# Top-2 experts: adding weighted expert outputs to the token rows by indirect transfers, with the final matrix folded into W2

## What was changed

- The final multiplication by Wf is moved ahead of the experts: while the scatter runs, TensorE forms W2 Wf and b2 Wf for each of the 8 experts (W2 now arrives transposed, one expert at a time) and ScalarE copies them to SBUF. The experts' second product then gives rows that only have to be weighed and added.
- Every row of `xs` is 4 words longer: token number, lower weight, difference of the weights, slot of the upper choice. The scatter carries them along; VectorE computes the weights before the scatter instead of behind it.
- While linear attention runs, GpSimd adds `bf` to each finished tile and SyncE stores it into `total_out` in HBM.
- In `run_experts` VectorE multiplies a tile's output by its rows' weights, and GpSimd adds the tile to `total_out` by an indirect transfer that adds at its destination; each waits until the one before it has landed. The buffers of a tile's rows and outputs are rings of 4, a row buffer being free once its tile has been added.
- `combine` is replaced by `finish`: 8 plain fetches of 512 KB, statistics on VectorE, the root on GpSimd, scale and shift on ScalarE, 8 stores.

```diff
+ROW = D + 4
...
@@ -422,7 +423,7 @@
             sp.dma_start(bo, io.bo).then_inc(bo_in, 16)
             shift(0, 0)
             sp.dma_start(io.sorted_x.rearrange("(t p) d -> p t d", p=P),
-                         io.zeros.unsqueeze(1).to_broadcast([P, MAX_TILES, D])).then_inc(cleared, 16)
+                         io.pad.unsqueeze(1).to_broadcast([P, MAX_TILES, ROW])).then_inc(cleared, 16)
             for g in range(2):
...
@@ -1000,6 +1003,13 @@
+            sp.dma_start(bf[:], io.bf).then_inc(S["bf_in"], 16)
+
+            def keep_rest(c):
+                sp.wait_ge(S["rest_ready"], c + 1)
+                sp.dma_start(io.total[ds(P * c, P), :], rest[:]).then_inc(mem.rest_stored, 16)
+
+            run_rounds(sp, keep_rest, TILES)
...
+            def residual(c):
+                pool.wait_ge(S["x_ready"], c + 1)
+                wait(pool, mem.rest_stored, 16 * c)
+                nc.gpsimd.tensor_tensor(rest[:], mem.xs[:, ds(c, 1), :].rearrange("p o d -> p (o d)"), bf[:], ALU.add).then_inc(S["rest_ready"], 1)
+
             def side_by_side(c, more):
                 if more:
                     input_root(c + 2)
                 output_roots(c + 1)
                 final_root(c)
                 net_root(c + 1)
+                residual(c)
...
+        passed = xT[:, 0].rearrange("p k t -> p (k t)")[:, 0:MAX_TILES * NE].rearrange("p (m e) -> p m e", e=NE)
...
+        w2T = [x[:, j].rearrange("p t d -> p (t d)").rearrange("p (k n) -> p k n", k=KD) for j in range(2)]
...
+            for dst, src in ((wf, io.wf), (b2, io.b2)):
+                sp.dma_start(dst[:], src).then_inc(S["fold_in"], 16)
+            for dst, src in ((moe.w1, io.w1), (moe.w3, io.w3), (moe.b1, io.b1), (moe.b3, io.b3), (moe.own_slots, io.own_slots)):
                 sp.dma_start(dst[:], src).then_inc(moe.w_in, 16)
+
+            sp.wait_ge(S["xT_ready"], GROUPS)
+            for e in range(NE):
+                wait(sp, S["w2_ready"], e - 1)
+                sp.dma_start(w2T[e % 2], io.w2[:, e]).then_inc(w2_in[e % 2], 16)
 
         @block.gpsimd
         def _(pool):
-            pool.wait_ge(S["slots_ready"], 2)
+            pool.wait_ge(S["slots_ready"], 1)
+            pool.wait_ge(S["rows_ready"], 4)
             for t in range(TILES):
                 for i in range(TOP):
                     at = bass.IndirectOffsetOnAxis(ap=moe.slot[:, i, t:t + 1], axis=0)
-                    nc.gpsimd.indirect_dma_start(io.sorted_x, at, mem.xs[:, t, :], None).then_inc(S["scattered"], 16)
+                    nc.gpsimd.indirect_dma_start(io.sorted_x, at, mem.rows[:, t, :], None).then_inc(S["scattered"], 16)
             pool.wait_ge(S["scattered"], 16 * TOP * TILES)
...
+            for e in range(NE):
+                act.wait_ge(S["b2_ready"], e + 1)
+                a(moe.b2[:, e], sums[:, 1, 0:D], ACT.Copy).then_inc(S["b2_out"], 1)
+                act.wait_ge(S["w2_ready"], e + 1)
+                a(moe.w2[:, e].rearrange("p k n -> p (k n)"), turned[:, e % 2].rearrange("p a t -> p (a t)"), ACT.Copy).then_inc(S["w2_out"], 1)
...
+            ch.link(v.scalar_tensor_tensor(weights[:], rank[:], TOP - 0.5, gate[:], ALU.is_lt, ALU.mult))
+            ch.link(v.tensor_tensor(match[:], slots[:], high[:, :].unsqueeze(2).to_broadcast([P, TILES, NE]), ALU.is_equal))
+            ch.link(v.tensor_tensor(match[:], match[:], weights[:], ALU.mult))
+            ch.mark(v.reduce_sum(moe.weight[:, 0, :], match[:], AX.X))
+            ch.link(v.tensor_tensor(weights[:], weights[:], match[:], ALU.subtract))
+            ch.link(v.reduce_sum(moe.weight[:, 1, :], weights[:], AX.X))
+            v.tensor_copy(mem.rows[:, :, D].bitcast(I32), tokens[:]).then_inc(S["rows_ready"], 1)
+            v.tensor_copy(mem.rows[:, :, D + 1], moe.weight[:, 1, :]).then_inc(S["rows_ready"], 1)
+            v.tensor_tensor(mem.rows[:, :, D + 2], moe.weight[:, 0, :], moe.weight[:, 1, :], ALU.subtract).then_inc(S["rows_ready"], 1)
+            v.tensor_copy(mem.rows[:, :, D + 3], high[:]).then_inc(S["rows_ready"], 1)
             ch.link(v.tensor_tensor(passed[:], tile_numbers[:, :].unsqueeze(2).to_broadcast([P, MAX_TILES, NE]),
                                     after_tile[:, :].unsqueeze(1).to_broadcast([P, MAX_TILES, NE]), ALU.is_ge))
             ch.link(v.reduce_sum(expert[:], passed[:], AX.X))
             ch.link(v.tensor_scalar(expert[:], expert[:], NE - 1.0, None, ALU.min))
             v.tensor_copy(moe.expert[:], expert[:]).then_inc(S["slots_ready"], 1)
...
+            pe.wait_ge(S["fold_in"], 32)
+            pe.wait_ge(S["xT_copied"], GROUPS)
+            pe.wait_ge(S["logit_out"], GROUPS)
+            for e in range(NE):
+                wait(pe, S["b2_out"], e)
+                for k in range(KD):
+                    last = mm(sums[:, 1, 0:D], b2[:, k, e:e + 1].to_broadcast([P, P]), wf[:, k], start=k == 0, stop=k == KD - 1)
+                last.then_inc(S["b2_ready"], 1)
+                pe.wait_ge(w2_in[e % 2], 16 * (e // 2 + 1))
+                wait(pe, S["w2_out"], e - 1)
+                for m in range(4):
+                    for k in range(KD):
+                        last = mm(turned[:, e % 2, m // 2, D * (m % 2):D * (m % 2) + D], w2T[e % 2][:, k, P * m:P * m + P], wf[:, k],
+                                  start=k == 0, stop=k == KD - 1)
+                last.then_inc(S["w2_ready"], 1)
...
+        RING = 4
+        x, xT = sb("m_x", [P, RING, ROW]), sb("m_xT", [P, 2, KD, P])
         h1, h3, h, hT = (sb(n, [P, 2, HID]) for n in ("m_h1", "m_h3", "m_h", "m_hT"))
-        y = sb("m_y", [P, 2, D])
+        y, part, factor = sb("m_y", [P, RING, D]), sb("m_part", [P, 2, D]), sb("m_factor", [P, RING, 2])
...
-                for j in range(2):
-                    n = 2 * r + j
-
-                    wait(sp, S["xT_ready"], n - 1)
+                for j in range(RING):
+                    n = RING * r + j
+
+                    wait(sp, added[j], 16 * r)
                     sp.dma_start(x[:, j, :], io.sorted_x[ds(P * n, P), :]).then_inc(x_in[j], 16)
 
             run_rounds(sp, tiles, ROUNDS)
 
         @block.gpsimd
         def _(pool):
-            def tiles(r):
-                for j in range(2):
-                    n = 2 * r + j
-                    pool.wait_ge(S["y_out"], n + 1)
-                    pool.dma_start(io.sorted_y[ds(P * n, P), :], y[:, j, :]).then_inc(stored[j], 16)
-
-            run_rounds(pool, tiles, ROUNDS)
-            for j in range(2):
-                pool.wait_ge(stored[j], 16 * ROUNDS)
+            pool.wait_ge(mem.rest_stored, 16 * TILES)
+
+            for n in range(MAX_TILES):
+                r, j = divmod(n, RING)
+                wait(pool, added[j - 1], 16 * (r + (j > 0)))
+                at = bass.IndirectOffsetOnAxis(ap=x[:, j, D:D + 1].bitcast(mybir.dt.uint32), axis=0)
+                pool.wait_ge(S["y_out"], n + 1)
+                nc.gpsimd.indirect_dma_start(io.total, at, y[:, j, :], None, compute_op=ALU.add).then_inc(added[j], 16)
+            pool.wait_ge(added[RING - 1], 16 * ROUNDS)
...
             def output(e, n, r, j):
+
+                dve.wait_ge(x_in[j], 16 * (r + 1))
+                v.tensor_tensor(factor[:, j, 0:1], x[:, j, D + 3:D + 4], moe.own_slots[:, ds(n, 1)], ALU.is_equal).then_inc(S["matched"], 1)
+                dve.wait_ge(S["matched"], n + 1)
+                v.scalar_tensor_tensor(factor[:, j, 1:2], factor[:, j, 0:1], x[:, j, D + 2:D + 3], x[:, j, D + 1:D + 2],
+                                       ALU.mult, ALU.add).then_inc(S["factor_ready"], 1)
                 dve.wait_ge(S["y_ready"], n + 1)
-
-                wait(dve, stored[j], 16 * r)
-                v.tensor_tensor(y[:, j], small[:, j, D:2 * D], moe.b2[:, ds(e, 1), :].rearrange("p o n -> p (o n)"), ALU.add).then_inc(S["y_out"], 1)
+                v.tensor_tensor(part[:, j % 2], small[:, j % 2, D:2 * D], moe.b2[:, ds(e, 1), :].rearrange("p o n -> p (o n)"),
+                                ALU.add).then_inc(S["part_ready"], 1)
+                dve.wait_ge(S["factor_ready"], n + 1)
+                dve.wait_ge(S["part_ready"], n + 1)
+
+                wait(dve, added[j], 16 * r)
+                v.tensor_scalar(y[:, j], part[:, j % 2], factor[:, j, 1:2], None, ALU.mult).then_inc(S["y_out"], 1)
...
                 pe.wait_ge(x_in[j], 16 * (r + 1))
 
-                wait(pe, S["y_out"], n - 2)
+                wait(pe, S["part_ready"], n - 2)
                 for k in range(KD):
-                    last = turn(small[:, 1 - j, P * k:P * k + P], x[:, j, P * k:P * k + P], mem.ident[:])
+                    last = turn(small[:, 1 - j % 2, P * k:P * k + P], x[:, j, P * k:P * k + P], mem.ident[:])
...
-def combine(nc, io, mem, moe, sem):
+def finish(nc, io, mem, sem):
     ctx = ExitStack()
     with ctx:
         def sb(name, shape, dt=F32):
             return ctx.enter_context(nc.sbuf_tensor(name, shape, dt))
+        back, out = sb("o_back", [P, GROUPS, GT, D]), sb("o_out", [P, GROUPS, GT, D])
```

(160 more changed lines are left out.)

46 lines of the change are left out of this document (13 added, 33 removed).

## What the kernel has to compute

```python
gating = jax.nn.softmax(X @ Wg + bg, axis=-1)
top_k_indices = jnp.argsort(gating, axis=-1)[..., -TOPK:]
h1 = jnp.einsum('bsd,edh->bseh', X, W1) + b1
h3 = jnp.einsum('bsd,edh->bseh', X, W3) + b3
h = jax.nn.silu(h1 * h3)
expert_outputs = jnp.einsum('bseh,eho->bseo', h, W2) + b2      # HID 512, OUT 256
topk_out = jnp.take_along_axis(expert_outputs, top_k_indices[..., None], axis=2)
topk_w = jnp.take_along_axis(gating, top_k_indices, axis=-1)
mixed = jnp.sum(topk_w[..., None] * topk_out, axis=2)
return mixed @ Wf + bf
...
x = _layernorm(x + _L1_ffn_ref(x, ...), axis=-1)
```

## Where the time went without the edit

| | |
|---|---|
| time, median of 3 runs (range) | 3790.68 us (3780.91 to 3791.91) |
| profiled execution: time, span | 3787.2 us, 3785.5 us |
| TensorE busy / VectorE / ScalarE / GpSimd | 89% / 62% / 43% / 11% of the span |
| `route`, about 3080 to 3232 us | weights arrive until about 3130; granted clock 0.50 from 3100 on |
| of it the scatter, 3147 to 3229 us | 64 indirect transfers, GpSimd 969 ns each, one starts every 1.25 us; TensorE idle |
| a scattering transfer, issue to landing (median) | 2.4 us |
| 72 expert tiles, about 3232 to 3664 us | granted clock 1.00 from 3248 on |
| a store of 512 KB to the output, issue to landing | 3.1 us |

### One profiled run, no edit

The page is one execution under the profiler, slowest core; times in us unless marked ns, Lnnn a source line. Parts: engine busy times, 40 slices in busy tenths (PEclk is TensorE's granted clock), DMA queues, the critical chain, the costliest instruction groups (busy, mean ns, idle before and its releaser), DMA issues. The chain is left out here.

```text
span 3785.5 us, 59592 instructions
## 1 busy us (share of the span) xinstructions
PE 3363.3 (89%) x20276; PEld 2171.2 (57%) x20277; DVE 2334.9 (62%) x3751; ACT 1611.9 (43%) x2024; POOL 403.4 (11%) x517
## 2 busy tenths in 40 slices
PE   6999999999999999969867999999999970799975
PEld 3433333333333333346547999999999970466644
DVE  4789989898989899548874444343444412344437
ACT  3277767676767677813222322232232220222210
POOL 1100000000000000011200111111111105100026
PEclk9799999999999999989988999999999975899987
DMA  4731111112212110030000000000000043111113
GB/s 144 181 88 29 30 30 29 30 29 54 33 31 38 29 30 17 4 120 1 0 0 24 0 0 0 0 0 0 0 0 0 0 151 116 49 46 44 44 51 115
DMA packets 84884, 150.48 MB, mean 40 GB/s; under 512 B 16464, under 2 KB 53584, under 8 KB 81104
## 3 DMA queue, kind: packets, MB, share of 16 engines
q1 hardware_dynamic: 75088, 121.76, 13.0%
q0 software_dynamic: 9600, 26.23, 2.1%
HBM read 104.41 MB, written 52.69 MB: 42 GB/s over the span
## 5 line engine op out<-in xcount | busy, mean ns | idle before, releaser
L536 DVE TENSOR_REDUCE top<-scores 128x1 f32<-128x512 f32 (+1 forms) x2080 | 1278.5, 675 | 154.2 <-PE scores L588 150.1
L516 ACT ACTIVATE probs<-scoresT 128x1024 f32<-128x1024 f32 x1024 | 995.4, 1021 | 377.5 <-PE scoresT L606 375.1
L588 PE MATMUL scores<-kst,qst 48*128 48x512 f32 (+1 forms) x2080 | 792.2, 464 | 46.9 <-DVE top L536 10.9
L588 PEld LDWEIGHTS scores<-kst,qst 48*128 48x128 f32 x2080 | 364.2, 191 | 730.6 <-DVE top L536 680.7
L606 PE MATMUL scoresT<-qst,kst 49*128 49x512 f32 x2048 | 621.0, 435 | 21.2 <-issue 18.8
L620 PE MATMUL outT<-probs,vstage 128*32 128x512 f32 x4096 | 558.5, 618 | 0.2
L606 PEld LDWEIGHTS scoresT<-qst,kst 49*128 49x128 f32 x2048 | 304.9, 189 | 53.3 <-issue 23.6
L1160 DVE COPY attn<-B 128x1024 f32<-128x1024 f32 x32 | 39.2, 1224 | 208.5 <-PE B L1285 208.5
L1707 DVE TENSOR_TENSOR m_h<-m_first,e_b 128x512 f32<-128x512 f32 x72 | 49.8, 691 | 180.8 <-PE m_first L1754 180.8
L468 POOL COPY vstage<-values 128x272 f32 (+1 forms) x32 | 13.8, 431 | 1358.5 <-PE outT L620 1358.4
L620 PEld LDWEIGHTS outT<-probs,vstage 128*32 128x32 f32 x4096 | 81.2, 108 | 132.8 <-issue 128.9
(11 more groups left out here) (277 smaller groups left out, 5165.1 us busy)
## 6 DMA issues: line engine op xcount, KB each, us to landing
kst<-k_parts SPq DMA_DIRECT2D x192, 128.0 KB, 4.3
qst<-q_parts SPq DMA_DIRECT2D x192, 64.0 KB, 3.7
e_w<-in_L_ffn_W SPq DMA_DIRECT2D x3, 4096.0 KB, 25.5
sorted_x<-in_zeros SPq DMA_DIRECT2D x1, 9216.0 KB, 33.4
m_x<-sorted_x SPq DMA_DIRECT2D x72, 128.0 KB, 2.0
sorted_y<-m_y POOLq DMA_DIRECT2D x72, 128.0 KB, 2.0
q_parts<-probs SPq DMA_DIRECT2D x16, 512.0 KB, 4.4
k_parts<-probs SPq DMA_DIRECT2D x16, 512.0 KB, 4.9
```

Of the source, the lines that this page charges most:

```text
L516: nc.scalar.activation(probs[:, kt % RING, 1024 * half:1024 * half + 1024], scoresT[:, half], ACT.Exp).then_inc(p_ready, 1)
L536: v.reduce_max(top[:, par, c, n + (cols.start > 0), copy:copy + 1], scores[:, max_bank(k), cols], AX.X).then_inc(m_used, 1)
L588: nc.tensor.matmul(scores[:, max_bank(k), cols], qst[rows, j % RING, P * c:P * c + P], kst[rows, j % RING, 512 * n + cols.start:512 * n + ...
```

## A guess before measuring

The prediction took the last stage to set the time behind the experts, and TensorE, busy without a gap, the experts' stage. It summed 3790.7 - 77 + 3 - 3 + 2 to about 3716 us, between 3700 and 3745.

## Timing with the edit

The kernel now needs 1.7% less time.

| | before | after |
|---|---|---|
| time, median (range) | 3786.86 us (3780.91 to 3791.91) | 3719.26 us (3714.40 to 3723.95) |
| ratio, 95% interval | | 0.983 (0.9812 to 0.9847) |
| profiled execution, span | 3785.5 us | 3713.5 us |

The kernel became faster by 67.6 us, 1.7%; 3716 us were forecast. With starts taken from the two timelines the spans divide as follows. The last three stretches are those that the change rewrites.

A forecast was written before the change was run, and what follows sets the result against it.

The forecast's parts named there:

- The last stage in place of 113 us takes 36 us, and a saving of 77 us: Behind the experts: gathers, mixing, turning, projection and norm take about 113 us; the new stage takes 36 us, saving 77 us.
- VectorE's group: New last stage: VectorE, longest in each group, needs 4 x 414 + 4 x 159 ns and two small operations, about 2.7 us.
- 22 us for the 8 groups: New last stage: VectorE's work at about 2.7 us a group makes 22 us for 8 groups.
- 5 us for the first fetch: New last stage: about 5 us pass for the first of the 8 fetched pieces.
- 9 us for the last root, scaling and store: End of the new last stage: last group's root (1.04 us), scaling and 3.1 us store take some 9 us.
- The 3 us that the last add was to cost on top: End of the experts' stage: only the last adding transfer shows, costing about 3 us.
- The added transfers are hidden under the experts' 6 us a tile: Experts' stage: strictly serial adding transfers, about 1 us GpSimd plus 4 us landing, take 5 us a tile, hidden under 6.
- the danger that the prediction named as the strongest: Experts' stage: adds take over 7.2 us each; at 8 us a tile, 3860 us in all; chance of slower 0.08.
- The two or three operations added on VectorE: Experts' stage: with VectorE at 42% and TensorE busy 6 us a tile, the added operations fit.
- The fold hides under the scatter, 61 to 70 us: During the scatter of 82 us: forming W2 Wf takes 61 us, perhaps 70 with a cold start, and is hidden.
- A warmer TensorE gives 3 us back: After the fold: a warmer TensorE gives some 3 us back.
- Weights ahead of the scatter 1 to 2 us, residuals nothing: Before the scatter, computing weights costs 1 to 2 us; stored residuals cost nothing, as GpSimd is mostly idle there.

## Afterwards

### Why the prediction was right, and which of its steps missed

**The main cause.** The kernel is 67.6 us faster because the last stage, from its first fetch to the end, fell from 112.6 to 27.5 us, which is 85 us; a slower experts' stage and a longer `route` gave 21 us of it back. Before, two lanes of nearly equal length ran side by side there: GpSimd with 8 indirect gathers of 1.26 us and a root, 11.3 us for each of 8 groups, and VectorE with weighing, adding and the norm, 11.2 us for a group, 2.3 us of it waiting for a root that GpSimd reached behind gathers (with plain fetches in their place 9.8 us). The change removes both. Plain fetches in place of the gathers took 16.5 us from the stage, keeping only the norm took 11.3 us, and both at once took 59.9 us. The rest of the gain, down to 27.5 us, comes in the form of `finish` (8 fetches instead of 64, no wait for output buffers, scaling on ScalarE); these were not separated by a run.

**The last stage in place of 113 us takes 36 us, and a saving of 77 us: right in kind, too small.** The stage took 27.5 us, and from the last expert output to the end 122.4 us became 36.0 us, a gain of 86 us. The mis-sized term is VectorE's group: the prediction multiplied the mean duration of one operation by the count, 2.7 us, but neighbouring operations overlap, and a group started every 2.0 us (four statistics of 411 ns took 1.40 us). Of the 36 us forecast, 22 us for the 8 groups were 15.9 us, 5 us for the first fetch 4.2 us, and 9 us for the last root, scaling and store 7.4 us. The 3 us that the last add was to cost on top do not show: from the last output to the first transfer of the last stage 9.8 us passed before and 8.5 us after.

**The added transfers are hidden under the experts' 6 us a tile: wrong in its consequence.** Their serial rate was estimated well enough: 5 us a tile were forecast, and the last two adds started 3.97 us apart with GpSimd waiting only for the landing. So the danger that the prediction named as the strongest, adds of over 7.2 us each, did not come. The Trainium skill, in "DMA: Bandwidth & Descriptors", section "Rules for kernel authors", says that an accumulate reads its destination and writes it later with nothing holding the bytes in between, so that the earlier transfer's semaphore must be waited for; the kernel does so, and no run here left that wait out. What the prediction did not follow is what the landing releases: the tile's row buffer, in a ring of 4. From a written output to TensorE's use of the next rows in that buffer 8.0 us passed early in the stage (0.8 us until the add's issue, 5.1 us from there until SyncE's fetch, 2.1 us for the fetch and the turn's start) and 6.9 us in its middle. A ring of 4 leaves 6.75 us for it when TensorE starts a tile every 5.82 us, as it did with rings of 8. So the turns came a little late again and again, and the 72 tiles took 440.2 us instead of 425.3 us. With rings of 8 they took 426.1 us and the kernel 3701.6 us; with overwriting transfers, which land 1.4 us sooner, 426.4 us in rings of 4. The two or three operations added on VectorE do fit, as was said: they were all there in the ring of 8.

**The fold hides under the scatter, 61 to 70 us: hidden, and shorter.** It took 37.6 us; again the overlap of instructions. The prediction took 379 ns for each; the groups show 397 ns and more, but one started about every 0.22 us at full clock. Leaving the product with Wf out of the old last stage altogether changed nothing (3782.55 against 3782.24 us), so by itself moving it bought no time; it is what allows weighed rows to be added straight into the result.

**A warmer TensorE gives 3 us back: wrong.** After the fold TensorE idled for 60.5 us; its granted clock, 0.93 from 3140 to 3180 us, was 0.50 from 3180 to 3230 us and still in the experts' first 5 us, as before the change. The Trainium skill, in "TensorE: Matmul & The Clock Gate", section "What's actually happening", says that the default state is throttled and activity releases it; by that rule the trace agrees on the idle stretch. Another stretch does not follow it: from 3100 to 3120 us, in `route`, TensorE's rows are busy for all 20 us, before and after the change, at a granted clock of 0.50; there the measurement decides.

**Weights ahead of the scatter 1 to 2 us, residuals nothing: right as far as they go, but `route` grew by 6 us.** From slots ready to the first scatter 2.2 us became 4.0 us. Another 1.3 us went by before TensorE's first turn in `route`, behind one more small load that it waits for, and 3.1 us between that turn and the last gates, where the granted clock of the first 10 us was 0.50 instead of 0.67. TensorE had been idle for 11.4 us ahead of it instead of 10.1 us; that this is why the clock differs is not shown. GpSimd's added sum of a residual takes 0.73 us a tile, and through most of linear attention TensorE stayed as busy as before, 299 of 300 us from 2500 to 2800 us.

**The sum.** The last stretch gave 12 us more than the 74 us forecast (77 us less 3 us for the last add). The late row buffers and `route` took 19 us more than forecast, and the missing warm start 3 us; against that, the profiled execution was 6.5 us ahead when the last stages began, which is within what single executions differ by. So 3716 us and the measured 3719.3 us lie close by luck: misses of 10 to 20 us cancel, and the forecast set out from 3790.7 us, where the median of the kernel before is 3786.9 us. A gain of 75 us was forecast, 67.6 us were measured.

### What to carry to other kernels

Where a stage takes as long on two engines side by side, price a change by both lanes at once: one lane removed gave 11 or 16 us of 113 us, both gave 60 us. When a transfer's completion frees a buffer, add up the whole loop from one use of the buffer to the next, and hold it against ring depth times the period. Here a tile took 16.5 us from its turn to its output, and output to issue, landing, next fetch and next turn took 6.9 to 8.0 us more, against 4 times 5.82 us = 23.3 us. A transfer that is faster than a tile can still be too late. Do not multiply the mean duration of small neighbouring operations by their count; read the distance between the starts in the timeline.

### What the runs showed of the hardware that was not expected

- Adding at the destination makes an indirect transfer of 128 rows of 1 KB dearer at both ends: 1.55 against 0.95 us on GpSimd, 3.8 against 2.4 us to the landing. The tiles' stage moved 45 GB/s either way.
- The DMA share of that stage's windows was 0.29 with adding and 0.15 with overwriting transfers, at about the same GB/s, so with the addition the DMA engines were occupied twice as long. From 3260 to 3670 us GpSimd's DMA queue moved 8.9 MB in 9792 packets with adding and 9.3 MB in 3408 packets with overwriting.
- Four VectorE statistics of 128x256 take 1.40 us in a row at a mean of 411 ns each.
